# Three pairs of PSUM banks in turn for attention scores and maxima

**Profiler page.** One profiled execution on the slowest core, in us unless ns is written; L12 is line 12 of the kernel. 1 busy time (PEld: TensorE's weight loads), 2 busy tenths in 40 slices (PEclk: granted clock), 3 DMA queues, 4 the chain that ended last, 5 costly groups with the idle time before them and its releaser, 6 DMA issues.

```text
span 1510.2 us, 17909 instructions
## 1 busy us (share of the span) xinstructions
PE 1176.4 (78%) x6538; PEld 755.9 (50%) x6538; DVE 898.4 (59%) x1535; ACT 639.0 (42%) x841; POOL 165.4 (11%) x233
## 2 busy tenths in 40 slices
PE   5367997789878997798878987799778987787552
PEld 4123764266525662476426662476326652475442
DVE  3765665567565675567446756567456654444797
ACT  1345235633564245523553256424552255435320
POOL 1700100010001000010001000100001000100454
PEclk9569998999999997999799998899799988898765
DMA  4920433041313141033304131214104230010422
GB/s 96 268 75 2 86 81 90 2 86 33 86 53 64 24 102 69 15 72 90 81 1 86 32 78 61 50 37 102 69 2 86 60 89 10 16 32 32 145 74 73
DMA packets 57845, 98.56 MB, mean 65 GB/s; under 512 B 9208, under 2 KB 27928, under 8 KB 57504
## 3 DMA queue, kind: packets, MB, share of 16 engines
q1 hardware_dynamic: 56000, 90.08, 24.2%
q0 software_dynamic: 1760, 7.34, 1.7%
HBM read 69.51 MB, written 27.30 MB: 64 GB/s over the span
## 4 chain that ended last, share of the span: by engine, by line
PE 54%; DVE 22%; DMA 9%; ACT 7%; issue 5%; SPq 2%; POOL 0%; POOLq 0%; ACTq 0%; DVEq 0%
PE psum L578 7%; DVE NM L1219 7%; PE psum L620 7%; PE psum L776 7%; PE psum L721 6%; PE psum L698 6%; DMA qk_parts<-QT 6%; PE psum L729 4%; PE psum L608 4%; PE psum L782 3%; SPq L1632 2%; PE psum L761 2%; PE psum L504 2%; DMA KS<-qk_parts 2%; PE psum L538 2%
## 5 line engine op out<-in xcount | busy, mean ns | idle before, releaser
L1219 DVE TENSOR_REDUCE NM<-psum 128x2 f32<-128x1024 f32 x256 | 311.5, 1221 | 165.2 <-PE psum L578 165.2
L961 ACT ACTIVATE PR<-psum 128x1024 f32<-128x1024 f32 x256 | 251.2, 1023 | 176.8 <-PE psum L608 175.7
L578 PE MATMUL psum<-KS,QS 48*128 48x512 f32 x512 | 140.5, 543 | 92.5 <-DVE NM L1219 73.2
L608 PE MATMUL psum<-QS,KS 50*128 50x512 f32 x512 | 127.8, 500 | 43.6 <-issue 26.5
L620 PE MATMUL psum<-PR,VA 128*32 128x512 f32 x1024 | 159.2, 698 | 0.3 <-ACT PR L961 0.3
L578 PEld LDWEIGHTS psum<-KS,QS 48*128 48x128 f32 x512 | 58.4, 212 | 190.8 <-DVE NM L1219 156.0
L608 PEld LDWEIGHTS psum<-QS,KS 50*128 50x128 f32 x512 | 60.2, 221 | 99.4 <-issue 53.8
L776 PE MATMUL psum<-WUP_high,Hh 128*128 128x512 f32 x256 | 110.0, 430 | 0.0
L995 ACT ACTIVATE SG<-psum 128x512 f32<-128x512 f32 x64 | 38.1, 595 | 159.2 <-PE psum L729 159.2
L776 PE MATMUL psum<-WUP_low,Hh 128*128 128x512 f32 x256 | 105.0, 410 | 0.0
L1524 POOL CAST NMp<-NM 128x16 fp32r<-128x16 f32 x32 | 10.5, 329 | 784.0 <-DVE NM L1219 784.0
(11 more groups left out here) (191 smaller groups left out, 2387.2 us busy)
## 6 DMA issues: line engine op xcount, KB each, us to landing
qk_parts<-QT SPq DMA_DIRECT2D x32, 512.0 KB, 5.3
HW<-in_hyper SPq DMA_DIRECT2D x32, 512.0 KB, 4.1
QS<-qk_parts SPq DMA_DIRECT2D x96, 128.0 KB, 4.3
KS<-qk_parts SPq DMA_DIRECT2D x96, 128.0 KB, 4.1
XA<-in_x SPq DMA_DIRECT2D x8, 512.0 KB, 5.0
X<-in_x SPq DMA_DIRECT2D x8, 512.0 KB, 4.0
mid<-X SPq DMA_DIRECT2D x8, 512.0 KB, 2.7
x<-mid SPq DMA_DIRECT2D x8, 512.0 KB, 4.3
```

The source lines that it names most:

```text
L578: pe.matmul(psum[:, k + e, :], QS[rows, pair, t * P:(t + 1) * P], KS[rows, pair, :], start=True, stop=True, tile_position=(HALF * e, 0)).t ...
L608: pe.matmul(psum[:, k + e, :], KS[rows, pair, kc * P:(kc + 1) * P], QS[rows, pair, :], start=True, stop=True, tile_position=(HALF * e, 0)) ...
L961: act.activation(PR[:, step % 2, 2 * i:2 * i + 2, :], psum[:, 4 + 2 * i:6 + 2 * i, :], ACT.Exp, scale=SOFTMAX_SCALE).then_inc(*exped.up(b, ...
L1219: dve.tensor_reduce(NM[:, g, t, 2 * i:2 * i + 2], psum[:, k:k + 2, :], AX.X, ALU.max, negate=True).then_inc(*max_reduced.up(b, (pair, t)))
```

**Timings so far.**

| | us |
|---|---|
| median of 3 runs | 1520.67 (1511.62 to 1526.48) |
| the profiled execution: its own time, its span | 1512.0, 1510.2 |
| busy in the span: TensorE matmul (PE), VectorE (DVE), ScalarE (ACT), GpSimd (POOL) | 1176.4, 898.4, 639.0, 165.4 |
| mean granted TensorE clock | 0.88 of full speed |
| reductions of maxima, L1219, 256 of them: busy, idle before them | 311.5, 165.2 |
| exponentials, L961, 256 of them: busy, idle before them | 251.2, 176.8 |

**Computes.**

```python
q, k, v = split(x @ W_q.T), split(x @ W_k.T), split(x @ W_v.T)   # 16 heads of 16
attn = jax.nn.softmax(scale * jnp.einsum('bnqd,bnkd->bnqk', q, k), axis=-1)
o = jnp.einsum('bnqk,bnkd->bnqd', attn, v)
```

**Change tried.** Scores and units of maxima go round three pairs of banks, (4, 5), (6, 7) and (0, 1), in the order of their use. The 16 units stand two in each of the steps 0 to 7. The maxima are turned in steps 5 and 9 instead of 6 and 11. The groups of the output are turned at the third step of the next group instead of the second. The norm of the next batch starts after step 8 instead of step 10, and both of its halves go through bank 2. ScalarE takes both exponentials of step 4 before it copies the first group's output.

```diff
-UNITS = (2, 2, 1, 2, 2, 1, 2, 2, 1, 1)
-ROWS_AT = {6: 2, 11: 3}
+ROWS_AT = {5: 2, 9: 3}
+def attention_banks():
+    ring = itertools.cycle((0, 4, 6))
+    table = []
+    for step in range(HEADS):
+        some = step < HEADS - LEAD
+        score0, unit0 = next(ring), next(ring) if some else None
+        score1, unit1 = next(ring), next(ring) if some else None
+        table.append(((score0, score1), (unit0, unit1) if some else ()))
+    return table
+BANKS = attention_banks()
...
-    take(attn, 10)
+    take(attn, LEAD)
     nn = f["norm_next"](n) if more else idle(0)
-    alternate(6, (attn, 1), (nn, 1))
+    alternate(8, (attn, 1), (nn, 1))
...
# TensorE (and the same places on VectorE, ScalarE, GpSimd)
             def norm(b, kind, th):
-                return turned(b, kind, th, (th, th) if kind == "A" else (2 * th, 2 * th + 1))
+                return turned(b, kind, th, (2, 2) if kind == "A" else (2 * th, 2 * th + 1))
             def norm_next(n):
-                halves_ = [norm(n, "A", th) for th in range(2)]
-                for turn in range(5):
-                    next(halves_[0])
-                    if turn == 3:
-                        yield
-                    next(halves_[1])
+                first, second = (norm(n, "A", th) for th in range(2))
+                for flows in ((first, second), (first, second), (first,), (first,), (first, second), (second,), (second,)):
+                    for flow in flows:
+                        next(flow)
                     yield
...
-                    pair, k = GP * g + i, 4 + 2 * i
+                    pair, k = GP * g + i, BANKS[step][0][i]
...
                     scores(step, 0)
-                    if count:
-                        maxima(b, *next(later), 0)
+                    if some:
+                        maxima(b, *next(later), some[0])
                     scores(step, 1)
                     if step:
                         products(step - 1)
-                    if kc == 1 and g:
+                    if kc == 2 and g:
                         group_turned(g - 1, 2)
                     if step in ROWS_AT:
                         rows_turned(b, ROWS_AT[step], 2)
-                    if count > 1:
-                        maxima(b, *next(later), 0)
+                    if some:
+                        maxima(b, *next(later), some[1])
                     yield
# ScalarE
                 for step in steps:
                     exps(step, 0)
+                    exps(step, 1)
                     if step == G:
                         act.wait_ge(*mixed.at(b, G - 1))
                         act.activation(OA[:, 0, :], psum[:, 3, :], ACT.Copy).then_inc(*oa_first.up(b))
-                    exps(step, 1)
# VectorE: in a step first unit, group_norm (now kc == 2), second unit, group_out
```

More of the change, by code:

```diff
@@ L1 @@
+import itertools
 from contextlib import ExitStack
@@ L636, in attention @@
                     g, kc = divmod(step, G)
-                    count = UNITS[step] if step < len(UNITS) else 0
+                    some = BANKS[step][1]
                     if step == 0:
@@ L959, in exps @@
                         act.wait_ge(*mixed.at(b, step - 2))
+                    k = BANKS[step][0][i]
                     act.wait_ge(*scored.at(b, (step, 2 * i + 1)))
-                    act.activation(PR[:, step % 2, 2 * i:2 * i + 2, :], psum[:, 4 + 2 * i:6 + 2 * i, :], ACT.Exp,
+                    act.activation(PR[:, step % 2, 2 * i:2 * i + 2, :], psum[:, k:k + 2, :], ACT.Exp,
                                    scale=SOFTMAX_SCALE).then_inc(*exped.up(b, (step, i)))
@@ L1081, in l2l3 @@
                 yield
-            f = dict(constants=lambda: act.wait_ge(*const_made.at(0, "va")), norm=norm, norm_next=lambda n: idle(6),
+            f = dict(constants=lambda: act.wait_ge(*const_made.at(0, "va")), norm=norm, norm_next=lambda n: idle(7),
                      split_qkv=split_qkv, qk_next=qk_next, load_weights=lambda: None, v_next=v_next, rows=make_rows,
@@ L1153, in scaled @@
                     bias = None if beta is None else vecs[:, beta * KC + c, b:b + 1]
-                    src = psum[:, th, 2 * P * c:2 * P * (c + 1)] if kind == "A" else psum[:, 2 * th + c, 0:2 * P]
+                    src = psum[:, 2, 2 * P * c:2 * P * (c + 1)] if kind == "A" else psum[:, 2 * th + c, 0:2 * P]
                     return dve.tensor_scalar(dst, src, g, bias, ALU.mult,
@@ L1249, in attention @@
                     g, kc = divmod(step, G)
-                    count = UNITS[step] if step < len(UNITS) else 0
-                    if count:
-                        maxima(b, *next(later), 0)
+                    some = BANKS[step][1]
+                    if some:
+                        maxima(b, *next(later), some[0])
+                    if kc == 2 and g:
+                        group_norm(g - 1, 2)
+                    if some:
+                        maxima(b, *next(later), some[1])
                     if kc == 0 and g >= 2:
                         group_out(g - 1)
[L1255 to L1258, removed]
                     yield
@@ L1749, in l2l3 @@
                 yield
-            f = dict(constants=constants, norm=lambda b, kind, th: idle(5), norm_next=lambda n: idle(6),
+            f = dict(constants=constants, norm=lambda b, kind, th: idle(5), norm_next=lambda n: idle(7),
                      split_qkv=lambda: None, qk_next=qk_next, load_weights=lambda: None,
```

**Estimate beforehand.** Early attention was taken as bound by matmuls waiting for reductions, with neither TensorE nor VectorE full. Terms 1.5 + 3 + 1 + 1 - 1 = 5.5 us a batch, 44 us in eight, gave 1477 us, range 1450 to 1508.

**Outcome.** The edit saved 4.1% of the run time.

The kernel took 1459.59 us after the change (1447.80 to 1461.26, 4 runs) and 1519.30 us before (4 runs): ratio 0.9591, 95% interval 0.9522 to 0.9661. The profiled execution took 1460.36 us with a span of 1458.6 us, 51.6 us less than the span before. The mean granted TensorE clock is 0.876 against 0.88.

The account below looks back on a forecast made before the run.

Parts of the forecast that it names:

- The wait for the stored rows: Attention, behind the last units: maxima turned in step 9, not 11, hide their store; about 3 us a batch of 3.31 idle goes.
- slower matmuls behind it: Attention, just after the wait for the store of the maxima: perhaps 1 us a batch of slower matmuls goes too.
- This part gains only about 1.5 us a batch: Attention's first ten steps: two-unit steps take about 3.2 us against 3.82, steps 8 and 9 some 2 each; gain 1.5 us.
- The norm, 1 us won: Before the next batch's projections: the norm ends earlier, so most of the 1.49 us idle goes; 1 us a batch.
- bank 2, 1 us lost: Transposes of groups, rows and norm share bank 2, where TensorE waits for VectorE: about 1 us a batch lost.
- The way to the slower side: Attention: two-unit steps take 4.2 us, bank 2 costs 2 us more; 10 us a batch lost, about 1557 us; chance 0.09.

**Why the prediction was right, and where it was off.**

The time of 1459.59 us lies in the range that was given (1450 to 1508) and the direction is right; the gain is 59.7 us where 44 was the forecast, 7.5 us a batch against 5.5.

The main cause is that the maxima of the second group of units are turned and stored two steps earlier, so that the scores of step 12 no longer wait for the store. It was tested in the kernel with the change but the norm of before: with this one number put back, turning in step 11 instead of 9, and all else alike, the time went from 1473.99 to 1517.54 us, 5.4 us a batch, and the time of the kernel before (1514.46 us on that chip) was back. Turning in step 9 needs the units done by then. The ring with two units a step ends them 3.7 us sooner (in batches of a like clock, those in which the same early products ran at half clock), and without the ring the change took 1500.15 us.

- **The wait for the stored rows: named rightly, sized too small.** The forecast took 3 us for the wait and 1 us for slower matmuls behind it. It is 3.3 to 3.4 us of idle time, and behind it the granted clock is 0.60 to 0.71 in the mean for 4 to 6 us: products of 1.76 to 1.94 us in place of 1.06 in every batch, and slower transposes. Together 5.4 us by the medians, 5.96 by the traces, 5.6 in batches of a like clock. This is the term that was mis-sized, and it makes most of the difference between 5.5 and 7.5 us a batch. The Trainium skill, in "TensorE: Matmul & The Clock Gate", Part 1, says that half rate is the array's default and that activity releases it; the trace agrees in kind: after a wait in which TensorE was busy for 0.61 us of 3.90 the products took 1.76 us, and with TensorE at work throughout (5.88 us of 5.90) they were back at 1.07.

- **"This part gains only about 1.5 us a batch", the loop of units: right at a like clock, though not by its own figures.** A step was to take 3.2 us; at full clock it took 3.37, and the chain was as described: second score pair behind a reduction, products, second unit. In batches with two early products at half clock the products of step 9 start 36.7 us behind the first scores before and 35.2 after: 1.5 us. (The figures of the forecast, 16 units of 1.91 against 8 steps of 3.2 and 2 of 2 us, give 1.0, so that the 1.5 came out is in part luck.) The forecast held no steps at half clock, where a step takes 4.83 us. In the profiled executions, 27 of the 40 products of steps 0 to 4 ran at half clock after and 14 before, and up to the products of step 9 a batch took 37.74 us after and 36.69 before: 1.05 us more. Whether the ring makes half clock more frequent is open, since two kernels with the same instructions in these steps had 14 and 25.

- **What the forecast left out: without the ring the early rows gain little.** With the banks of before, but the units packed into eight steps, early rows and early norm, the kernel took 1500.15 us. The units' loop then holds up the products of step 9 by 4.45 us a batch against the ring: 3.2 us by the loop itself, the rest with more matmuls at half clock. The Trainium skill, in "Perfetto Trace Analysis", section "Matmuls", asks that independent groups of matmuls rotate through different banks, so that the reading of one overlaps the next; the two times, 1459.59 with the rotation and 1500.15 without, agree. How much of the gain needs the ring is still open, since early rows without packed units were not tried. In batch 1 of the kernel before the maxima were ready to be turned at 285.49 us (the end of GpSimd's last instruction on them) and the products of step 9 were done at 287.11, so turning in step 10 could have come some 2.4 us before 289.51, by an estimate from these rows.

- **The norm, 1 us won, and bank 2, 1 us lost.** The wait of the projections, 1.49 us, went to nothing, and a wait of 0.90 us for bank 2 came, both close to what was said. With the old norm put back the kernel took 1473.99 us against 1459.59, and gained 40.5 us on the kernel before where the whole change gained 59.7 on the same kernel run beside it: 1.8 to 2.4 us a batch, where the two terms came to zero. The 95% intervals of the two ratios (0.9645 to 0.9757, 0.9522 to 0.9661) just meet. That run also took away the third pair of banks behind step 7. In batches of a like clock this costs 1.36 us up to the products of step 9, where a score pair waits 1.20 us for the last reduction; behind them 2.29 us are lost, with a wait of 2.16 us for the norm.

- **The way to the slower side** was a step of 4.2 us and 2 us more at bank 2. Half-clock steps were worse than that, 4.83 us, but they were one to five of eight in a batch, and two units of the kernel before took 5.23 us at half clock; bank 2 cost 0.90 us.

**What to carry to other kernels.**

A faster loop is worth what comes due earlier because of it: here the units ended 3.7 us sooner, and with their maxima still turned in step 11 the kernel took 1517.54 us against 1514.46; with the store of the maxima moved two steps forward the wait of 3.3 us and the clock behind it were won in each of eight batches. Look for the small result that goes through memory and comes back, and start it so early that independent work covers its trip. When a wait of TensorE is priced, add what the matmuls behind it cost at the lower clock; when a loop is priced, reckon its step at both clocks; and when two profiles are compared, compare stretches of a like clock.

**What the runs showed of the hardware.**

The granted clock fell without a long stop. With the units in one pair of banks and two in each step, TensorE's matmuls were busy for 4.38 of 5.80 us, with idle stretches of 1.2 us, and the clock was then 0.50 for the next 5.20 us. With the ring, where the one idle stretch of a step was 0.97 to 1.13 us, that did not happen in steps 5 to 7 of any batch. The kernel before had stretches of 1.2 us as well and 3 products of steps 5 to 7 at half clock in eight batches, so idle stretches of this length do not always bring the clock down, and what does was not tested.

How long the half clock at the start of the attention lasted differed from batch to batch with the same instructions: one to five of the first five products. Two kernels alike in steps 0 to 7 had 14 and 25 such products of 40 in their profiled executions, and a step of 4.83 us against 3.37 makes that 11 x 1.46 = 16 us of the span. A difference of that size between two single executions says nothing here.
